# Four GNN layers on one core: where the pairs of edge ends and the chunk and run tables are made

## The chip, the cores and the metric

One core of one Trainium2 chip runs the kernel. The metric is the device time of one launch in microseconds (us), lower is better. The engines are named as in the profile: PE (TensorE), DVE (VectorE), ACT (ScalarE), POOL (GpSimd), SP (SyncE, which only issues DMAs and waits). SPq, ACTq and POOLq are DMA issues on those engines' queues.

## What is computed

Four graph layers run one behind the other over the same graph of 6250 nodes and 200000 edges, `src` and `dst`, with the edges sorted by `dst`. Behind each comes a residual and a layer norm:

```python
x = _layernorm(x + softmax_layer(x, edge_attr_64, src, dst))   # first pass over the edges
x = _layernorm(x + gcn_layer(x, edge_index, W1, b1, W2, b2))   # two neighbour sums
x = _layernorm(x + cgcnn_layer(x, edge_attr_128, src, dst))
x = _layernorm(x + pna_layer(x, edge_index, edge_attr_16))     # two layers
```

The first layer gathers `x[src]` for every edge, adds the edge's 64 features and takes a softmax-weighted sum over the edges of each node. The second (GCN) needs only, for each node, the sum of its neighbours' rows, twice:

```python
msg = h[s] * norm[:, None]
out = jax.ops.segment_sum(msg, d, num_segments=num_nodes)
```

## The kernel before

**Passes.** The kernel knows seven passes, `SOFT, GCN1, GCN2, STAT, MSG, PNA1, PNA2`. SOFT is the first pass over all edges. It treats them in NB = 196 blocks of 2 x 512 edges, in IT = 49 iterations of U = 4 blocks; iteration 0 and the last are written out, the others are a hardware loop on each engine (`Fori`). Each engine runs its own program in order, and semaphores tie them together.

**One block of SOFT.** POOL issues eight indirect DMAs that gather 128 rows of `x` each (`rows`, L620) with indices that DVE has copied to `idx_src` four blocks ahead (`copy_indices`, L1393). SP loads the edge features (`attr_load`, L382, issued once `columns` of two blocks before is done), stores zeros (`seed_work`) and loads masks. PE adds gathered rows and features into PSUM (`columns`, L782 and L785) and, further on, multiplies for the decays and the degrees. DVE runs three scans, compares and transposes (`soft_step`). ACT takes two exponentials and issues four DMAs that store the block's runs (`runs_out`, L1114); a buffer of runs is used again four blocks later. POOL may start block b+4 once `columns` of block b is done and its indices are there.

**Node phase.** Behind SOFT come `counts()`, then `pipeline(soft_merge, soft_out, scaled_table(1))`, mostly on DVE, then `node_phase_done()`, which raises `s_free`.

**GCN1.** The kernel builds the dense adjacency in 37 tiles (MT). Its DVE program, `neighbour_sums(GCN1)`, is in this order: `step_tables()`, `split_table()`, `keys(0)`, `run_tables()`, then the loop over tiles with `one_hots` (L1909). `step_tables` first clears two small pieces (`s_kl` to 1), waits for five loads by SP (L448 to L455: all of `dst`, all of `src`, each as 125 rows of 1600 numbers, and the last edge of each chunk of 128 edges as single 4-byte elements), makes the pair (key, low index) of every edge (L1863 to L1866, `s_kl` to 2), upon which SP stores the pairs to DRAM (`near_d`, 1.6 MB). It then makes the table of chunks (L1868 to L1887) with two rounds of small matmuls on PE (`count_chunks`), and raises `s_kl` to 3. `split_table` splits the node table into three bf16 parts (L1892 to L1895). `keys(0)` needs the first tile's pairs, which POOL fetches from `near_d` (`near_edges`, L644) when `s_free`, `s_kl` 3 and the stores are there. PE transposes them (L915), ACT copies them out (L1206), and only then can `one_hots` begin. `run_tables` (L1927 to L1949) makes small tables on where runs begin and end, with two rounds on PE (`run_ends`). POOL makes three iotas for these tables (L636 to L638).

The tables lie in `dlo` and `arena`, and their sums in PSUM bank `ph`: all three are in use while SOFT runs.

Of the kernel before, what the change touches and what calls it, by code (L numbers as in the profile page):

```python
# [17 lines left out]
N, E, F = 6250, 200000, 64  # L18
P = 128
# [5 lines left out]
U = 4  # L25
# [68 lines left out]
def gnn_kernel(nc, x, src, dst, ea128, ea16, ea64, W0, b0, W1, b1, W2, b2, fcw, fcb, bn1w, bn1b,  # L94
# [15 lines left out]
    with ctx:  # L110
# [55 lines left out]
        at_lo = arena[:, 0:CT * P // 2].bitcast(bf16).rearrange("p (t n) -> p t n", t=CT)  # L166
        at_hi = arena[:, 1024:1024 + CT * 20].bitcast(bf16).rearrange("p (t n) -> p t n", t=CT)[:, :, 0:MT]
        pos_i, pos_lo, pos_hi = (arena[:, 1600 + n * 20:1600 + n * 20 + CT] for n in range(3))
        held, behind = (arena[:, 1700 + n * 40:1700 + n * 40 + MT] for n in range(2))
# [7 lines left out]
        small_f = dlo[:, :, :].rearrange("p b n -> p (b n)").bitcast(f32)  # L177
# [164 lines left out]
        def _(sp):  # L342
# [98 lines left out]

            def adjacency_moves(p):

                if p == GCN1:
                    sp.wait_ge(s_free, 1)
                    sp.wait_ge(s_kl, 1)
                    by_row = lambda a: a.rearrange("(p n) -> p n", p=EQ)
                    sp.dma_start(dst_n, by_row(dst)).then_inc(s_nat, 16)  # L448
                    sp.dma_start(src_n, by_row(src)).then_inc(s_nat, 16)
                    full, left = (CT - 1) * P, CH - 1 - (CT - 1) * P  # L450
                    sp.dma_start(last_i[:, 0:CT - 1].unsqueeze(2), dst[0:full * P].rearrange("(t p k) -> p t k", p=P, k=P)[:, :, P - 1:P], allow_slow_non_contiguous=True)\
                      .then_inc(s_nat, 16)
                    sp.dma_start(last_i[0:left, CT - 1:CT], dst[full * P:(full + left) * P].rearrange("(p k) -> p k", k=P)[:, P - 1:P], allow_slow_non_contiguous=True)\
                      .then_inc(s_nat, 16)
                    sp.dma_start(last_i[left:left + 1, CT - 1:CT], dst[E - 1:E].rearrange("(a n) -> a n", a=1)).then_inc(s_nat, 16)  # L455
                    sp.wait_ge(s_kl, 2)
                    flat_d = near_d.rearrange("c n -> (c n)")
# [34 lines left out]
            for p in range(7):  # L492
# [15 lines left out]
                if p not in GCN:  # L508
# [16 lines left out]
                    if p == MSG:  # L525
# [3 lines left out]
                        for n in range(NB - 7, NB):  # L529
                            rows_store(n // U, n % U)  # L530
# [48 lines left out]
        def _(g):  # L579
# [85 lines left out]
            for p in range(7):  # L665
# [15 lines left out]
                else:  # L681
# [18 lines left out]
                    with g.Fori(1, IT) as i:  # L700
                        for u in range(U):
                            rows(p, i, u)
# [1426 lines left out]
```

## Time and profile before

| | us |
|---|---|
| median of 3 runs | 10502.92 (10498.28 to 10504.43) |
| the profiled execution | 10503.08 |
| its span | 10501.3 |
| SOFT, first gather to last transposes | about 43 to 2033 |
| node phase of SOFT | 2034 to 2210 |
| node phase's end to the first `one_hots` | 2209.7 to 2259.3 |
| GCN1's tiles | 2259 to about 2890 |

The profile is of one execution. Its span runs from the first to the last instruction; 1.8 us of the measured time lie outside. A row of the time line gives start, duration, engine, line, operation, output<-input with shape, how often, and in brackets how long the engine had been idle and what ended that.

### The profile page before, as it was taken

What the parts mean: (1) busy time and instruction counts of PE and PEld (TensorE: products, weight loads), DVE (VectorE), ACT (ScalarE), POOL (GpSimd) and SP (SyncE); (2) the same over time, 40 slices, a digit from 0 to 9 for tenths busy, and PEclk for the clock granted to TensorE, in tenths of its full rate; (3) what the DMA queues carried; (4) which work ended last, traced back from release to release, by engine and by line L of the source; (5) the groups of instructions that cost most, each with busy time, mean ns of one, the idle gap of its engine ahead of it and who ended that gap; (6) DMA issues with size and microseconds to landing.
All of it is one profiled execution on the core that took longest, in us unless ns stands there. A gap on an engine that the chain in (4) does not pass through costs nothing.

```text
span 10501.3 us, 124256 instructions
## 1 busy us (share of the span) xinstructions
PE 5546.5 (53%) x33999; PEld 4453.2 (42%) x33999; DVE 6573.3 (63%) x9196; ACT 2244.1 (21%) x3204; POOL 7162.2 (68%) x7048
## 2 busy tenths in 40 slices
PE   4666666549986666666644423333333433333333
PEld 3444444348885455554432223333333333333333
DVE  6777777789913555555579955555555555555556
ACT  1111111138800111111148811111111111111111
POOL 6777777616613777777767747777777577777774
PEclk8778777769998888888865555555555655555556
DMA  8777777625486777777756625555555355555552
GB/s 183 195 195 195 195 195 195 159 81 208 195 325 232 234 234 234 238 237 238 238 193 224 226 54 126 124 124 125 126 125 125 75 124 124 125 126 124 125 125 67
DMA packets 2347310, 1784.10 MB, mean 170 GB/s; under 512 B 1805829, under 2 KB 1977610, under 8 KB 2342282
## 3 DMA queue, kind: packets, MB, share of 16 engines
q1 hardware_dynamic: 828055, 930.52, 26.8%
q10 hardware_dynamic: 1303632, 566.52, 20.2%
q0 software_dynamic: 215456, 284.72, 11.7%
q8 instruction: 119, 1.95, 0.1%
q14 instruction: 48, 0.39, 0.0%
HBM read 921.34 MB, written 861.11 MB: 170 GB/s over the span
## 4 chain that ended last, share of the span: by engine, by line
POOL 54%; issue 21%; DVE 12%; PE 5%; ACT 4%; DMA 2%; SPq 1%; POOLq 0%; DVEq 0%; ACTq 0%
POOL arena L620 52%; DVE obuf L1909 3%; ACT arena L1131 2%; ACT arena L1133 2%; POOL feat L712 2%; PE ph L946 2%; PE pn L946 1%; DVE arena L1463 1%; DVE neg L1909 1%; DVE pos L1909 1%; DMA arena<-in_x_dram,idx_src 1%; DVE work L1452 0%; PE pn L782 0%; DVE arena L1491 0%; PE pn L785 0%
## 5 line engine op out<-in xcount | busy, mean ns | idle before, releaser
L620 POOL DMA_INDIRECT arena<-table_d,idx_src x3136 | 2959.1, 944 | 1121.5 <-issue 955.3
L784 PE MATMUL pn<-work,wblk 128*128 128x128 f32 x3136 | 1048.6, 438 | 2388.6 <-DMA arena<-table_d,idx_src 2388.6
L784 PEld LDWEIGHTS pn<-work,wblk 128*128 128x128 f32 x3136 | 837.4, 327 | 2527.2 <-issue 1844.2
L620 POOL DMA_INDIRECT arena<-in_x_dram,idx_src x1568 | 1496.3, 954 | 514.6 <-issue 471.0
L620 POOL DMA_INDIRECT arena<-tsrc_d,idx_src x1568 | 1479.6, 944 | 477.9 <-issue 477.6
L1393 DVE TENSOR_SCALAR idx_src<-src_all 128x8 int32 (+1 forms) x784 | 147.9, 190 | 2317.5 <-PE pn L785 1589.5
L785 PE MATMUL pn<-ident,arena 128*128 128x128 f32 x4704 | 1373.3, 391 | 0.0
L785 PEld LDWEIGHTS pn<-ident,arena 128*128 128x128 f32 x4704 | 1174.4, 306 | 0.0
L1491 DVE STREAM_TRANSPOSE arena<-work 128x512 f32<-128x512 f32 x1568 | 991.3, 680 | 98.2 <-DVE work L1452 98.2
L1452 DVE TENSOR_TENSOR_SCAN work<-keep,work,pn 128x512 f32<-128x512 bf16 x588 | 752.9, 1280 | 249.8 <-PE ph L797 205.2
L774 PE MATMUL pn<-work,weT 128*128 128x512 f32 x784 | 554.7, 797 | 664.3 <-DMA arena<-tsrc_d,idx_src 635.1
L782 PE MATMUL pn<-ident,attr 128*128 128x128 f32 x1568 | 417.1, 358 | 501.9 <-DMA arena<-in_x_dram,idx_src 490.4
L629 POOL TENSOR_SCALAR arena<-feat,bnsc,bnbi 128x512 f32<-128x512 f32 x392 | 496.9, 1275 | 225.2 <-DVE work L1572 96.2
L776 PEld LDWEIGHTS pn<-ident,arena 128*128 128x128 f32 x3136 | 510.2, 231 | 266.5 <-issue 266.5
L782 PEld LDWEIGHTS pn<-ident,attr 128*128 128x128 f32 x1568 | 332.3, 259 | 652.0 <-issue 558.4
L1124 ACT ACTIVATE work<-pe_ 128x1024 f32<-128x1024 f32 x196 | 200.7, 1024 | 1781.0 <-PE pe_ L755 1781.0
L1216 ACT ACTIVATE feat<-pn 128x784 bf16<-128x784 f32 x592 | 487.5, 825 | 121.8 <-PE pn L926 113.4
L776 PE MATMUL pn<-ident,arena 128*128 128x128 f32 x3136 | 498.9, 312 | 0.0
L1452 DVE TENSOR_TENSOR_SCAN work<-pe_,work 128x512 f32<-128x512 f32 x392 | 495.9, 1265 | 0.0
L1452 DVE TENSOR_TENSOR_SCAN work<-pos,work,pn 128x512 f32<-128x512 bf16 x392 | 492.2, 1256 | 0.0
L1452 DVE TENSOR_TENSOR_SCAN work<-neg,work,pn 128x512 f32<-128x512 bf16 x392 | 491.9, 1255 | 0.0
L774 PEld LDWEIGHTS pn<-work,weT 128*128 128x128 f32 x784 | 155.7, 247 | 709.3 <-issue 344.8
(402 smaller groups left out, 11153.9 us busy)
## 6 DMA issues: line engine op xcount, KB each, us to landing
runs_d<-arena ACTq DMA_DIRECT2D x2352, 192.0 KB
adj_d<-feat SPq DMA_DIRECT2D x37, 3136.0 KB, 10.8
seed_d<-nothing SPq DMA_DIRECT2D x392, 256.0 KB
arena<-seed_d SPq DMA_DIRECT2D x392, 256.0 KB, 6.7
attr<-in_edge_attr_dram SPq DMA_DIRECT2D x392, 256.0 KB
feat<-total_d SPq DMA_DIRECT2D x196, 512.0 KB
keep<-keep_d SPq DMA_DIRECT2D x588, 128.0 KB
feat<-adj_d SPq DMA_DIRECT2D x37, 1600.0 KB, 9.1
```

The lines of the kernel that those rows point to most:

```text
L620: g.indirect_dma_start(out=to, out_offset=None, in_=table, in_offset=bass.IndirectOffsetOnAxis(ap=idx, axis=0))\
L629: g.tensor_scalar(zbuf[:, u, part * BLK:(part + 1) * BLK], totals[:, u, part * BLK:(part + 1) * BLK], bnsc[:, part:part + 1], bnbi[:, part ...
L774: mm(to, weT[:, :], eT[:, s, h * BLK:(h + 1) * BLK], start=True, stop=False, skip_group_check=True)
L776: last = mm(to[:, j:BLK:J], gat[:, u, j, h, :], ident[:, :], start=False, stop=True, skip_group_check=True)
L782: mm(to, attr[:, u % 2, j * P:(j + 1) * P], ident[:, :], start=True, stop=False, skip_group_check=True)
L784: mm(to, wblk[:, PNA.index(p), j, :], feat_to[u], start=True, stop=False, skip_group_check=True)
L785: last = mm(to, gat1[:, u, j * P:(j + 1) * P], ident[:, :], start=(p in (GCN1, GCN2)), stop=True, skip_group_check=True)
L946: last = mm(to[:, j * 3 * F:(j + 1) * 3 * F], adj[:, m % 2, j * NT + w, :], tsp[:, w, :], start=(k == 0), stop=(w == NT - 1), skip_group_c ...
L1216: A(adj[:, m % 2, :, g * GROUP:(g + 1) * GROUP].rearrange("p k (b n) -> p k b n", b=2), pn[:, 2 * (k % 2):2 * (k % 2) + 2, 0:4 * KC].rearr ...
L1452: return SCAN(res[:, s, k, 1:BLK + 1], mask, data, res[:, 1 - s, k, BLK:BLK + 1], ALU.mult if mul else ALU.add, ALU.add if mul else ALU.mi ...
L1491: last = V.transpose(to[:, k, :, :], of.rearrange("p (m c) -> p m c", c=SQ))
L1909: last = TT(to.rearrange("p n (c d) -> p n c d", d=2), pairs[:, m % 2, k, n * HOT:(n + 1) * HOT, :].unsqueeze(2).broadcast_to([P, HOT, wid ...
```

## The change

`step_tables` is cut in two, `node_pairs` and the rest, and both go into the pass SOFT together with `run_tables`, the PE parts, the iotas and the loads and stores. DVE runs iterations 1 to 4 of SOFT written out and puts `node_pairs` behind iteration 2, `step_tables` behind 3, `run_tables` behind 4. PE puts `count_chunks` behind iteration 3 and `run_ends` behind 4. POOL's iotas stand behind iteration 2. SP issues the three element loads behind its iteration 1; ACT issues the loads of `dst` and `src` behind its iteration 1 and the stores of the pairs behind 3. The tables move from `dlo` and `arena` to `obuf`, and the sums from `ph` to a bank of `pt`; both are free in SOFT. In GCN1, one clearing of `earlier`, `split_table` and `keys(0)` stay ahead of the tiles. POOL's `near_edges` still waits for `s_free`.

```diff
-            def adjacency_moves(p):
+            def chunk_ends():
+                sp.wait_ge(s_kl, 1)
...
                 if p == GCN1:
-                    sp.wait_ge(s_free, 1)
-                    sp.wait_ge(s_kl, 1)
-                    sp.dma_start(dst_n, by_row(dst)).then_inc(s_nat, 16)
-                    sp.dma_start(src_n, by_row(src)).then_inc(s_nat, 16)
...
-                    sp.wait_ge(s_kl, 2)
-                    sp.dma_start(flat_d[0:2 * E].rearrange("(p n) -> p n", p=EQ), pair_n.rearrange("p n k -> p (n k)")).then_inc(s_nat, 16)
...
+                    elif p == SOFT:
+                        soft_moves(1)
+                        chunk_ends()
+                        with sp.Fori(2, IT) as i:
+                            soft_moves(i)
...
+            def step_indices():
                 g.wait_ge(s_kl, 1)
...
+                    if p == SOFT:
+                        for i in (1, 2):
+                            for u in range(U):
+                                rows(p, i, u)
+                        step_indices()
+                    with g.Fori(3 if p == SOFT else 1, IT) as i:
...
+                if p == SOFT:
+                    for i in range(1, 4):
+                        body(i, False)
+                    count_chunks()
+                    body(4, False)
+                    run_ends()
+                with pe.Fori(5 if p == SOFT else 1, IT - 1) as i:
...
+                if p == SOFT:
+                    body(p, 1, False)
+                    act.wait_ge(s_kl, 1)
+                    act.dma_start(dst_n, by_row(dst)).then_inc(s_nat, 16)
+                    act.dma_start(src_n, by_row(src)).then_inc(s_nat, 16)
+                    body(p, 2, False)
+                    body(p, 3, False)
+                    act.wait_ge(s_kl, 2)
+                    act.dma_start(flat_d[0:2 * E].rearrange("(p n) -> p n", p=EQ), pair_n.rearrange("p n k -> p (n k)")).then_inc(s_nat, 16)
+                    act.dma_start(flat_d[2 * E:2 * E + 3 * P].rearrange("(p n) -> p n", p=P), none_f).then_inc(s_nat, 16)
+                with act.Fori(4 if p == SOFT else 1, IT - 1) as i:
...
+            def node_pairs():
+                dve.wait_ge(s_nat, 16 * 5)
+                link(TS(hi_n, src_n, 7, None, ALU.logical_shift_right))
+                link(TS(src_n, src_n, P - 1, None, ALU.bitwise_and))
+                link(STT(pair_n[:, :, 0], dst_n, float(NT), hi_n, ALU.mult, ALU.add))
+                link(V.tensor_copy(pair_n[:, :, 1], src_n))
+                dve.sem_inc(s_kl, 1)
...
+                if p == SOFT:
+                    link(V.memset(last_i[:, CT - 1:CT], 1 << 20))
+                    link(V.memset(none_f, -1e6))
+                    dve.sem_inc(s_kl, 1)
+                    for i, tables in ((1, None), (2, node_pairs), (3, step_tables), (4, run_tables)):
+                        for u in range(U):
+                            step(p, i, u, False)
+                        if tables:
+                            tables()
+                with dve.Fori(5 if p == SOFT else 1, IT - 1) as i:
...
                 if p == GCN1:
-                    step_tables()
+                    link(V.memset(earlier, 0.0))
                     split_table()
                     keys(0)
-                    run_tables()
```

## Rows read from the trace of the kernel before

**Rows 1.** The page: head, and the chain that ended last by engine.
```profile
span 10501.3 us, 124256 instructions
...
POOL 54%; issue 21%; DVE 12%; PE 5%; ACT 4%; DMA 2%; SPq 1%; POOLq 0%; DVEq 0%; ACTq 0%
```

**Rows 2.** Busy time by stage, the stretch of SOFT; columns end with clock, DMA share, GB/s.
```profile
100.00:2030.00 1930.00, 1197.52 (x5579) 831.14 (x5577) 1456.36 (x2311) 314.91 (x482) 1452.12 (x1525) 0.79 0.74 196
```

**Rows 3.** Waits in SOFT, 100 to 2020: us in total, times, longest.
```profile
DVE feat L1475 <- PE pn L785: 473.6, 96, 10.9
...
POOL arena L620 <- DVE idx_src L1393: 6.1, 20, 0.3
```

**Rows 4.** Time line of DVE, node phase's end to the first one-hots.
```profile
2209.98 0.06 DVE L1855 MEMSET dlo<- 128x1 int32 x1 [0.28 <-DVE tab L1779]
...
2225.57 0.18 DVE L1860 TENSOR_SCALAR dlo<-dlo 128x13 int32<-128x13 int32 x1 [15.40 <-DMA dlo<-in_dst_dram]
...
2226.20 0.99 DVE L1863 TENSOR_SCALAR feat<-feat 125x1600 int32<-125x1600 int32 x1
...
2228.25 1.82 DVE L1865 SCALAR_TENSOR_TENSOR feat<-feat 125x1600 f32<-125x1600 int32 x1
...
2232.30 1.89 DVE L1872 TENSOR_TENSOR arena<-iota,arena 128x1664 bf16<-128x1664 bf16 x1
...
2239.09 3.42 DVE L1892 CAST arena<-tab 128x3136 bf16<-128x3136 f32 x1
...
2253.03 0.29 DVE L1901 TENSOR_SCALAR arena<-arena,dlo 128x128 f32<-128x128 f32 x1
...
2259.29 1.22 DVE L1909 TENSOR_TENSOR obuf<-arena,iota 128x2048 bf16<-128x2048 bf16 x1
```

**Rows 5.** Time line of PE and ACT in the same stretch.
```profile
2253.38 0.70 PE L915 MATMUL pe_<-ident,arena 128*128 128x128 f32 x2 [16.30 <-DVE arena L1901]
...
2254.11 0.60 ACT L1206 ACTIVATE arena<-pe_ 128x512 bf16<-128x512 f32 x1 [45.83 <-PE pe_ L915]
```

**Rows 6.** The line L644 of POOL: its gathers' time to landing.
```profile
DMA to landing us min/median/max: 2.7/2.8/3.5
```

**Rows 7.** Time line of POOL: the largest of the three iotas.
```profile
2210.59 0.25 POOL L638 IOTA dlo<- 128x128 f32 x1
```

**Rows 8.** Time line, DVE and POOL beside each other ahead of SOFT's first block.
```profile
61.07 1.79 DVE L1417 TENSOR_TENSOR pos<-feat 128x1568 bf16<-128x1568 int32 x1
61.63 2.04 POOL L620 DMA_INDIRECT arena<-in_x_dram,idx_src  x1 [0.30 <-issue]
...
63.98 1.62 POOL L620 DMA_INDIRECT arena<-in_x_dram,idx_src  x1 [0.31 <-issue]
...
64.51 0.98 DVE L1424 TENSOR_SCALAR feat<-feat 128x1568 int32<-128x1568 int32 x1
...
65.91 1.72 POOL L620 DMA_INDIRECT arena<-in_x_dram,idx_src  x1 [0.31 <-issue]
```

**Rows 9.** Groups of instructions from 0 to 188.6: gathers and index copies so far.
```profile
L620 POOL DMA_INDIRECT arena<-in_x_dram,idx_src x115 | 111.6, 970 | 71.7 <-DVE idx_src L1393 38.7 <-issue 32.9
...
L1393 DVE TENSOR_SCALAR idx_src<-src_all 128x8 int32 (+1 forms) x17 | 3.2, 205 | 0.0
```

**Rows 10.** Time line in SOFT's iteration 0: DVE after a stall, and POOL.
```profile
115.56 0.15 DVE L1475 COPY feat<-feat 128x1 f32<-128x1 f32 x1 [10.87 <-PE pn L785]
...
115.56 0.94 POOL L620 DMA_INDIRECT arena<-in_x_dram,idx_src  x1 [0.30 <-issue]
```

**Rows 11.** Time line of SP and PE: features of one block issued, and used.
```profile
129.92 1.46 SPq L382 DMA_DIRECT2D attr<-in_edge_attr_dram  x2
...
142.50 0.38 PE L782 MATMUL pn<-ident,attr 128*128 128x128 f32 x2
```

**Rows 12.** Time line of SP: the element loads behind the loads of dst and src.
```profile
2211.49 10.49 SPq L453 DMA_DIRECT2D dlo<-in_dst_dram  x1
```

**Rows 13.** DMA queues, 2211 to 2226 (loads): packets, MB, share of 16 engines.
```profile
q1 hardware_dynamic: 1853, 1.61, 33.0%
```

More of the change, by code:

```diff
@@ L165, in gnn_kernel @@
         firsts, earlier, joint = (arena[0:MT, spare + n * P:spare + (n + 1) * P] for n in (2, 3, 4))
[L166 to L169, printed above, removed]
+        at_lo = obuf_f[:, 0:CT * P // 2].bitcast(bf16).rearrange("p (t n) -> p t n", t=CT)
+        at_hi = obuf_f[:, 1024:1024 + CT * 20].bitcast(bf16).rearrange("p (t n) -> p t n", t=CT)[:, :, 0:MT]
+        pos_i, pos_lo, pos_hi = (obuf_f[:, 1600 + n * 20:1600 + n * 20 + CT] for n in range(3))
+        held, behind = (obuf_f[:, 1700 + n * 40:1700 + n * 40 + MT] for n in range(2))
         EP = E // EQ
@@ new lines, in step_tables @@
+            def step_tables():
+                dve.wait_ge(s_c, 19)
+                link(TS(last_i, last_i, 1, None, ALU.logical_shift_right))
+                link(V.tensor_copy(last_c, last_i))
+                link(TT(last_c, last_c, chunk_c, ALU.add))
+                link(V.tensor_copy(pos_i.bitcast(i32), last_c))
+                for part, op, by in ((pos_lo, ALU.bitwise_and, P - 1), (pos_hi, ALU.logical_shift_right, 7)):
+                    link(TS(part.bitcast(i32), pos_i.bitcast(i32), by, None, op))
+                    link(V.tensor_copy(part, part.bitcast(i32)))
+                link(TT(at_lo, iota[:, :].unsqueeze(1).broadcast_to([P, CT, P]), pos_lo.unsqueeze(2).broadcast_to([P, CT, P]), ALU.is_equal))
+                link(TT(at_hi, iota[:, 0:MT].unsqueeze(1).broadcast_to([P, CT, MT]), pos_hi.unsqueeze(2).broadcast_to([P, CT, MT]), ALU.is_equal))
+                dve.sem_inc(s_pick, 1)
+                dve.wait_ge(s_used, 1)
+                link(V.tensor_copy(held, pt[:, 0, 0:MT]))
+                dve.sem_inc(s_pick, 1)
+                dve.wait_ge(s_used, 2)
+                link(V.tensor_copy(behind, pt[:, 0, 128:128 + MT]))
+                link(SCAN(cpos, ones[:, 0:MT], behind, 0.0, ALU.mult, ALU.add))
+                link(TT(cpos, cpos, behind, ALU.subtract))
+                link(TT(cpos, cpos, pt[:, 0, 64:64 + MT], ALU.add))
+                link(TT(cpos, cpos, held, ALU.subtract))
+                link(V.tensor_copy(cidx, cpos))
+                dve.sem_inc(s_kl, 1)
+                link(TT(blk_of, step_p, cpos, ALU.subtract))
+                link(TS(key0, blk_of, -float(KC), None, ALU.mult))
```

140 lines of the change are left out of this document (50 added, 90 removed).

## The prediction

> **What bounds the kernel now.** I read the page first [rows 1]: the span is 10501.3 us, and over half of the chain that ended last is POOL. Then the busy time by stage [rows 2]: in SOFT, POOL is busy 1452 of 1930 us and DVE 1456, so these shares don't tell which of the two sets the pace. The waits do [rows 3]: DVE waited 473.6 us for PE's columns, which wait for gathers, while POOL waited for DVE's index copies for 6.1 us in all and never above 0.3 us. So SOFT goes at the pace of POOL: eight gathers a block, each 0.94 us with 0.30 us of issue behind it [rows 10], which is 1.25 us a gather and 10.0 us a block. DVE has some 473.6 / 193 = 2.4 us a block to spare there. Last I read the stretch between the node phase and the tiles of GCN1 on DVE's time line [rows 4]. It is one chain: two clearings at 2209.98, 15.40 us of waiting for the loads, the pairs, the chunk tables, at 2239.09 the split of the node table, at 2253.03 `keys(0)`, then the run tables, and at 2259.29 the first `one_hots`. Nothing else runs there that this could hide behind. Behind it come the tiles, on DVE without pause.
>
> **What is removed from this path.** From 2209.98 to 2239.09 stands `step_tables`: 29.1 us, of which 15.4 wait for loads [rows 4]. All of it goes. The clearing of `earlier` comes ahead of the split instead and costs about 0.3 us (as much as `keys(0)`, 0.29). `split_table`, 13.9 us from 2239.09 to 2253.03, stays and is now the first thing. `run_tables` stood between `keys(0)` and the first `one_hots`: 2259.29 - 2253.03 = 6.3 us. It covered the path from `keys(0)` over PE (transposes from 2253.38) and ACT (copy from 2254.11, 0.60 us, so done at 2254.71) [rows 5]. That cover goes, and what shows is 2254.71 - 2253.03 = 1.7 us. So 4.6 us are saved, not 6.3. Sum: 29.1 + 4.6 - 0.3 = 33.4 us.
>
> **What is late next.** `keys(0)` needs the first tile of pairs. POOL may fetch it as soon as `s_free` is up, since the stores and the third step of `s_kl` are far in the past. Its gather took 2.7 to 3.5 us to land [rows 6]. That lies within the 13.9 us of the split, so it costs nothing; without that cover it would cost 3.5 us. PE and ACT wait only for `keys(0)`. The tiles keep their period, since no instruction in them changes.
>
> **What is added to SOFT, on POOL.** POOL is the bound there, so each of its microseconds counts in full. The three iotas: at most 0.25 us each [rows 7], plus issue; I take 0.6 us (bounds 0.5 and 1.7, the latter with 0.30 of issue for each and a step of the same size between kinds of work). POOL's wait for `s_kl` 1 is for clearings of two iterations before, and costs nothing. The second item isn't in the code: wide DVE work beside gathers slows them. Ahead of SOFT's first block DVE ran a two-input comparison of 1.79 us and four one-input operations of about 0.98 us, and the three gathers in that time took 2.04, 1.62 and 1.72 us instead of 0.94 [rows 8]. That is 2.56 us lost for 1.79 + 4 x 0.98 = 5.7 us of wide DVE work, or 0.45 us for each. The change brings three operations of 0.99, one of 1.82 and one of 1.89 us of this kind [rows 4] into SOFT: 6.7 us, so 3.0 us on POOL. Bounds: 0 if each falls where POOL needs nothing, 6.7 if each stops it for its whole length. I take 3.0, since the nearest row has the same kinds and sizes. The other forty or so are of 0.2 us and like the index copies that POOL passes already. Together 3.6 us, bounds 0.5 and 8.4.
>
> [...]
>
> **What is added to SOFT, on DVE.** `node_pairs` is 3 x 0.99 + 1.82 = 4.8 us, 4.9 with its gaps, the chunk tables about 8.5 us (the rest of 2225.57 to 2239.09), the run tables about 6 us, in gaps of one iteration (40 us). DVE recovers 2.4 us a block, 9.6 us between two of them, more than each costs. The lead that it has: at 188.6 it has copied 17 blocks' indices, while POOL has begun 115 gathers, which is block 14.4 [rows 9]. Counting from 0, block 16 is ready 1.7 blocks or 17 us ahead of need. 8.5 us of lateness are hidden. If that cover were gone, all 19 us would be on the path. A row shows the cover at work: in iteration 0 DVE stood still for 10.87 us, and POOL went on with 0.30 us between gathers [rows 10].
>
> **What is added to the queues.** On SP the three element loads stand behind iteration 1 and ahead of the features of block 8. There SP issued at 129.92 what PE used at 142.50 [rows 11], 12.6 us of room, and behind this still the lead of DVE. Before, one of these loads held SP for 10.49 us [rows 12]; I read this as standing behind the large loads of `dst` and `src` on the same queue, which now go by ACT. Bounds on SP 1 and 10.5 us; both fit in the 12.6. Their cost is nothing. On ACT the loads of `dst` and `src` stand ahead of the stores of block 8 and of the exponentials of block 10 behind them, which DVE needs. They move 1.6 MB with 33.0% of 16 engines busy [rows 13], that is some 5 of 16 engines, for 13 us. ACT's next issue may be held so long: 0 to 13 us on ACT, of which its idle time takes some 5, since it works little in SOFT (315 of 1930 us [rows 2]). So DVE may be up to 8 us late, then 4.9 for `node_pairs`: 13 of 17 us of lead. The store of the pairs is as large and meets the chunk tables: 8 + 8.5 = 16.5, less what DVE recovers between. Cost taken 0, upper bound in a rival. DVE waits for these loads only behind block 11, some 30 us after their issue; before, they took 15.4.
>
> **The sum.** 33.4 - 3.6 = 29.8 us less than the profiled execution's 10503.1 us (span 10501.3 plus 1.8 outside; the median of the runs, 10502.9, is the same within their spread): 10473.
>
> **The rivals.** *Shut out in full.* POOL loses the whole 6.7 us of wide work, plus 0.6: 33.4 - 7.3 = 26.1, giving 10477. For it: one gather grew by 1.10 us under one operation. Against: 2.56 of 5.7 us. [...]
> *The lead is used up.* The delays on ACT and SP add to the tables before DVE has recovered. Worked out: 13 (ACT) + 4.9 + 13 + 8.5 = 39.4 us, and with ACT's idle time counted for nothing and half of the expected recovery (1.2 us x 12 blocks = 14.4) a lateness of 25 against 17 us of lead: POOL stalls 8 us, giving 10481. For it: ACT feeds DVE. Against: the 10.87 us that vanished.
> *Bulk transfers dam ACT's queue, ending slower.* The place is the two issues on ACT. DMA engines are 74% busy in SOFT [rows 2]. If the five engines give a 13 us transfer only the 26% left, it takes 13 / 0.26 = 50 us. ACT and DVE stand, and each of two transfers costs 50 - 17 = 33 us on POOL: 66 - 29.8 = 36 us slower, 10539. The change ends slower from 32 us for each hold (twice 32 - 17 makes 30). [...]
> [...]
> *It doesn't do what it says.* Something that the trace can't show, such as code written out four times where there was a loop, or a slow first fetch in GCN1, takes the gain: 10500.
>
> **How the numbers follow.** Forecast 0.71, shut out in full 0.09, lead used up 0.10, dammed 0.05, not as it says 0.05. The forecast's own range is 10503.1 - 33.4 + 0.5 to + 8.4, less and plus some 2 us for chance meetings of gathers and DVE work in 1568 gathers: 10468 to 10480. With the lead used up in part, the range is 10467 to 10486; above it lie about 0.12, below it 0.05. A measurement can tell 0.2%, or 21 us, from no change: faster means below 10482. The forecast and the second case are faster nearly always, the third in half of its cases: 0.84. Slower are the dammed case and a part of the last: 0.06. The same: 0.10.
>
> **What would show it.** Right: DVE goes from the last product of the node phase over one clearing to the split (L1892 before) at once, with about 16 us to the first `one_hots` instead of 49.3 (2259.29 - 2209.98); SOFT ends 3 to 4 us later, with two to five gathers of 1.6 us or more near 190 to 270 us; POOL never waits long for index copies. Wrong: a POOL wait of several us for DVE in the first 300 us (lead used up), ACT issues of over 10 us (dammed), or POOL's fetch landing after the split.

## Result, and the profile after

The changed kernel takes 10470.83 us (median of 9 runs, 10466.45 to 10477.8), the kernel before in the same comparison 10500.87 us (9 runs, 10497.29 to 10505.7): a ratio of 0.9972, interval 0.9963 to 0.9981. That is 30.0 us faster by the medians and 32.3 us by the two profiled spans. The prediction said 10473, 29.8 us less.

The page of the changed kernel, its head and the engines of the chain that ended last, answers to [rows 1]:

```profile
span 10469.0 us, 123991 instructions
...
POOL 53%; issue 21%; DVE 13%; PE 5%; ACT 4%; DMA 2%; SPq 1%; POOLq 0%; ACTq 0%; DVEq 0%
```

It looks like the page of before. A change of 0.3% isn't read from shares, but by setting the same instruction in both time lines side by side (us from the start of the span to its start, or to its end where the row says so):

| the same instruction | before | after | difference | gained or lost since the line above |
|---|---|---|---|---|
| first gather of SOFT | 42.68 | 42.18 | -0.5 | |
| last gather of SOFT, its end | 2016.68 | 2021.27 | +4.6 | +5.1 |
| first gather of the runs | 2040.20 | 2045.93 | +5.7 | +1.1 |
| first clearing behind the node phase | 2209.98 | 2215.88 | +5.9 | +0.2 |
| first `one_hots` of GCN1 | 2259.29 | 2231.80 | -27.5 | **-33.4** |
| last `one_hots` of GCN1 | 2885.33 | 2857.14 | -28.2 | -0.7 |
| last gather of STAT, its end | 5335.22 | 5306.91 | -28.3 | -0.1 |
| first operation of MSG on POOL | 5377.56 | 5344.63 | -32.9 | **-4.6** |
| end of the span | 10501.3 | 10469.0 | -32.3 | +0.6 |

So three entries matter: SOFT costs some 5 to 6 us, the stretch ahead of GCN1 gives 33.4, and 4.6 us come from a place that the change doesn't touch.

The stretch ahead of GCN1, DVE's time line of the changed kernel (start, length, engine, line, operation, in brackets the wait ahead of it and what ended it); it answers to [rows 4]:

```profile
2215.88 0.17 DVE L2000 MEMSET arena<- 37x128 f32 x1 [0.29 <-DVE tab L1875]
2216.08 3.42 DVE L1952 CAST arena<-tab 128x3136 bf16<-128x3136 f32 x1
...
2230.02 0.29 DVE L1961 TENSOR_SCALAR arena<-arena,obuf 128x128 f32<-128x128 f32 x1
2231.80 1.23 DVE L1969 TENSOR_TENSOR obuf<-arena,iota 128x2048 bf16<-128x2048 bf16 x1 [1.48 <-ACT arena L1220]
```

and POOL's fetch of the first tile of pairs in the same time line:

```profile
2216.01 0.95 POOL L649 DMA_INDIRECT arena<-near_d,obuf  x1 [101.15 <-DVEq L1887]
```

One clearing, the split of the node table, `keys(0)`, then 1.48 us of waiting for PE's transposes and ACT's copy, then the comparisons: 2231.80 - 2215.88 = 15.9 us, where before it was 49.3 [rows 4]. With `keys(0)` itself this is 1.78 us (2231.80 - 2230.02), the cover that the run tables had given, which the prediction counted as 1.7. POOL issues its fetch at the very start of the split; its gathers on this line land 2.7 us behind their issue, so it is there long before `keys(0)`.

SOFT, the waits of DVE and POOL from 100 to 2020 us (us in total, times, longest), against [rows 3]:

```profile
DVE feat L1501 <- PE pn L795: 451.2, 96, 9.7
...
POOL arena L622 <- DVE idx_src L1419: 9.8, 32, 0.3
...
DVE work L1528 <- ACT pe_ L1160: 6.6, 2, 6.1
```

DVE waits 22 us less for PE, since it has some 19 us more work and 6.1 us of a new wait for ACT; POOL's longest wait for index copies is still 0.3 us. What POOL lost, it lost inside its gathers: summed over all 1568, what each took above 0.944 us is 20.9 us in the changed kernel and 16.1 in the kernel before, 4.8 of the 5.1 us. Time line of the changed kernel, DVE and POOL beside each other, at `node_pairs`, at the comparison of the chunk tables, and at the iotas; it answers to [rows 7] and [rows 8]:

```profile
164.89 0.95 POOL L622 DMA_INDIRECT arena<-in_x_dram,idx_src  x1 [0.30 <-issue]
...
166.49 0.96 POOL L622 DMA_INDIRECT arena<-in_x_dram,idx_src  x1 [0.16 <-issue]
...
192.95 0.95 DVE L1610 TENSOR_SCALAR feat<-feat 125x1600 int32<-125x1600 int32 x1
193.94 0.99 DVE L1611 TENSOR_SCALAR feat<-feat 125x1600 int32<-125x1600 int32 x1
194.96 1.82 DVE L1612 SCALAR_TENSOR_TENSOR feat<-feat 125x1600 f32<-125x1600 int32 x1
196.82 1.00 DVE L1613 CAST feat<-feat 125x1600 f32<-125x1600 int32 x1
...
193.32 1.73 POOL L622 DMA_INDIRECT arena<-in_x_dram,idx_src  x1 [0.30 <-issue]
195.35 2.58 POOL L622 DMA_INDIRECT arena<-in_x_dram,idx_src  x1 [0.30 <-issue]
...
235.64 1.89 DVE L1626 TENSOR_TENSOR obuf<-iota,obuf 128x1664 bf16<-128x1664 bf16 x1
...
236.75 1.61 POOL L622 DMA_INDIRECT arena<-in_x_dram,idx_src  x1 [0.30 <-issue]
```

Beside `node_pairs` two gathers took 1.73 and 2.58 us instead of 0.94: 2.4 us lost for 4.8 us of wide work. Beside the comparison one took 1.61: 0.7 us for 1.9. Together 3.1 us. The three iotas (165.85 to 166.33) stand between two gathers that start 1.60 us apart instead of 1.25: 0.35 us.

Some 2 us of SOFT's loss are in neither. They lie where the tables were put, in blocks 8 to 23: there the gathers' excess is 6.4 us, against 0.5 in the kernel before. Of it 3.1 us are the named operations, and 3.3 us stand in ten gathers that began beside the block's own comparison (L1540, L1514 in the kernel before), where the kernel before has two such gathers with 0.4 us.

The queues in the same time line (SPq and ACTq are issues; the three of SP are the element loads, L1333 and L1334 the loads of `dst` and `src`, L1128 the stores behind them), with what DVE then waited for; it answers to [rows 12]:

```profile
127.73 2.05 SPq L446 DMA_DIRECT2D obuf<-in_dst_dram  x1
129.83 1.15 SPq L448 DMA_DIRECT2D obuf<-in_dst_dram  x1
131.02 0.26 SPq L450 DMA_DIRECT2D obuf<-in_dst_dram  x1
...
157.43 0.90 ACTq L1333 DMA_DIRECT2D feat<-in_dst_dram  x1
158.36 1.74 ACTq L1334 DMA_DIRECT2D feat<-in_src_dram  x1
...
161.26 15.06 ACTq L1128 DMA_DIRECT2D runs_d<-arena  x3
...
177.57 0.69 DVE L1528 TENSOR_TENSOR work<-pn,work 128x512 f32<-128x512 f32 x1 [6.11 <-ACT pe_ L1160]
```

SP is held for 3.5 us, none of it by the element load that had taken 10.49 us [rows 12]. ACT is held for 15.1 us by three stores queued behind the two loads, and DVE is late by 6.1 us.

### The profile page after: what moved, and what is told of

Read it like the earlier page. It is cut to its first block, busy times and chain, and to the rows that moved or that the text cites. A ratio compares the mean times of both kernels' runs of the same rounds, so it can differ in the third digit from the quotient of the medians.

```text
span 10469.0 us, 123991 instructions
## 1 busy us (share of the span) xinstructions
PE 5542.5 (53%) x33999; PEld 4447.3 (42%) x33999; DVE 6576.6 (63%) x9196; ACT 2244.5 (21%) x3204; POOL 7180.1 (69%) x7048
## 3 DMA queue, kind: packets, MB, share of 16 engines
q1 hardware_dynamic: 827521, 927.32, 26.9%
## 4 chain that ended last, share of the span: by engine, by line
POOL 53%; issue 21%; DVE 13%; PE 5%; ACT 4%; DMA 2%; SPq 1%; POOLq 0%; ACTq 0%; DVEq 0%
POOL arena L622 51%; DVE obuf L1969 3%; ACT arena L1145 2%; ACT arena L1147 2%; POOL feat L722 2%; PE ph L956 2%; PE pn L956 1%; DVE arena L1489 1%; DVE neg L1969 1%; DMA arena<-in_x_dram,idx_src 1%; DVE pos L1969 1%; DVE work L1478 1%; DVE arena L1517 1%; PE pn L792 1%; PE pn L795 0%
## 5 line engine op out<-in xcount | busy, mean ns | idle before, releaser
L1517 DVE STREAM_TRANSPOSE arena<-work 128x512 f32<-128x512 f32 x1568 | 991.4, 680 | 97.9 <-DVE work L1478 97.9
## 6 DMA issues: line engine op xcount, KB each, us to landing
adj_d<-feat SPq DMA_DIRECT2D x37, 3136.0 KB, 10.8
```

What stands on the lines that cost most here:

```text
L1517: last = V.transpose(to[:, k, :, :], of.rearrange("p (m c) -> p m c", c=SQ))
```

## Experiments

The theory is that of the prediction: (a) the gain is the work taken off the stretch ahead of GCN1, microsecond for microsecond, less the cover that goes; (b) its price is paid inside POOL's gathers, about 0.45 us for each of wide DVE work; (c) holds of ACT and DVE cost nothing as long as they stay under DVE's lead of some 15 us. The rivals: POOL is shut out for the whole length of such work; the price goes by the kind of operation, and a two-input comparison costs clearly less; the lead is used up; a bulk transfer dams the queue for about 50 us.

The experiments ran on two other chips, whose kernel before gave 10549.46 us (10521.2 to 10566.53) and 10535.36 us (10531.64 to 10546.6), mostly through slower tiles in GCN1 (651 us in `t_after`, some 660 us in the later traces on both, against 625 us in the first trace of the changed kernel). Whole times are therefore set against others of the same chip only, and mechanisms are read from stretches. `t_before` and `t_after` are the two kernels unchanged, on the first of these chips.

> The kernel before once more, unchanged, for a second trace. Between the two traces on hand three stretches differ: SOFT's last gather is 4.6 us later after the change, the stretch from the node phase to the first one-hots is 33.4 us shorter, and from the last gather of STAT to the first affine of MSG it is 4.6 us shorter (5335.2 to 5377.6 before, 5306.9 to 5344.6 after). Theory A (the last one is chance from execution to execution): this trace has the STAT to MSG stretch somewhere between 36 and 43 us, not tied to 42.4. Theory B (the change made it shorter): it is 42.4 again, within 0.5 us. Both expect 49.3 us from the first clearing (2209.98) to the first one-hots.

> The changed kernel once more, unchanged, for a second trace. Theory A expects the STAT to MSG stretch to differ from the first trace's 37.7 us by a us or more, theory B expects 37.7 again. For SOFT: if the loss of 4.6 to 5.9 us is from the moved work, then gathers beside the pairs' operations again take 1.6 to 2.6 us and the ones there lose 2.4 us together, and ACT's store behind the loads of dst and src is again held for 13 to 16 us; what is left over (some 2 us) is from chance meetings and may be anything from 0 to 3.

They gave 10533.43 and 10490.98 us, one run each, so their difference of 42 us is not to be taken as the effect. By stretches: from the clearing to the first `one_hots` 49.4 and 15.9 us; from the first gather of SOFT to the end of the last 1979.64 us after the change against 1974.08, 5.6 us more; from STAT to MSG 42.3 and 37.6 us. All three entries of the table above appear a second time, and all three with nearly the same size. For the third this is what theory B of the expectations says, that the change made it shorter; the further traces below speak against it in the main.

**The gain, put back in two steps.** `run_back` puts the run tables back behind `keys(0)`, with PE's part of them; `tables_back` puts the chunk tables back ahead of the split as well. Pairs, loads and stores stay in SOFT. The edit of `tables_back`, without the moves on PE:

```diff
-                    for i, tables in ((1, None), (2, node_pairs), (3, step_tables), (4, run_tables)):
+                    for i, tables in ((1, None), (2, node_pairs), (3, None), (4, None)):
...
                     link(V.memset(earlier, 0.0))
+                    step_tables()
                     split_table()
                     keys(0)
+                    run_tables()
```

> run_tables and run_ends go back to their place between keys(0) and the first one-hots; all else stays as changed. By my sum run_tables covers the way of the first keys over PE and ACT there, so the stretch from the clearing of earlier to the first one-hots grows from 15.9 us by 4.6, to 20.5 us. The rival, that its whole 6.3 us show, expects 22.2; a rival by which the way over PE and ACT sets the start anyway expects 15.9. SOFT's last gather moves by less than 1 us, since run_tables has no wide operation.

> step_tables and run_tables and their PE parts go back to GCN1; only the pairs, all loads and the stores stay in SOFT. By my sum, of the 33.4 us the 15.4 of waiting and the 4.9 of the pairs stay gained, and 8.6 + 4.6 = 13.2 us come back: 29 us from the clearing of earlier to the first one-hots, and a time some 12.5 us above the changed kernel, near 10483, which is 17 us under the kernel before (ratio 0.9983). The rival, that the fetch of the first tile, no longer covered, comes late too: POOL can fetch once the chunk table is there, 8.8 us in, and lands within the split, so this rival would need 32 us or more.

Time line of DVE in `run_back`:

```profile
2214.04 0.17 DVE L2000 MEMSET arena<- 37x128 f32 x1 [0.29 <-DVE tab L1875]
...
2230.41 0.20 DVE L1648 COPY obuf<-pn 128x37 f32<-128x37 f32 x1 [1.50 <-PE pn L980]
...
2234.18 1.22 DVE L1969 TENSOR_TENSOR obuf<-arena,iota 128x2048 bf16<-128x2048 bf16 x1
```

and in `tables_back`:

```profile
2216.62 0.17 DVE L2000 MEMSET arena<- 37x128 f32 x1 [0.30 <-DVE tab L1875]
...
2225.29 3.42 DVE L1952 CAST arena<-tab 128x3136 bf16<-128x3136 f32 x1
...
2245.23 1.22 DVE L1969 TENSOR_TENSOR obuf<-arena,iota 128x2048 bf16<-128x2048 bf16 x1
```

The stretch takes 20.1 us in the first and 28.6 us in the second, against 15.9 in `t_after`: 4.2 us for the run tables and 8.5 us for the chunk tables. The remaining 20.8 us to the 49.4 of `t_before` are the pairs and the wait for their loads. So each part gives what its rows say, and the run tables, 5.8 us long in `run_back` (2228.39 to 2234.18), are worth 4.2 because some 1.5 us of them had covered the way over PE and ACT. Both stretches are within 0.4 us of what was expected. SOFT's last gather came 1.3 us sooner than in `t_after` in `run_back`, where less than 1 us was expected, and 2.0 later in `tables_back`: one trace of SOFT is no more exact than that. In whole times `run_back` gave 10499.52 us in one run, and `tables_back` 10533.57 us (10 runs, 10512.7 to 10558.89), a ratio of 0.9989 (0.9976 to 1.0001) to the kernel before (0.9985 by the two medians alone). With the pairs alone moved, the change is thus no longer told from nothing in this measurement, though the trace still shows its 20.8 us.

**What wide DVE work costs a gather.** Four kernels add one piece of work without use to each of SOFT's blocks from iteration 5 on, some 170 times, on data in SBUF, into a part of `feat` that SOFT doesn't use; nothing of the original work is left out.

```diff
 +                if p == SOFT:
+                    dve.wait_ge(s_nat, 16 * 7)
                 with dve.Fori(5 if p == SOFT else 1, IT - 1) as i:
                     for u in range(U):
                         step(p, i, u, False)
+                        if p == SOFT:
+                            TS(feat_f[0:EQ, 3 * EP:4 * EP].bitcast(i32), src_n, 7, None, ALU.logical_shift_right)
```

That is `wide_ts`; the wait, once ahead of the loop, is for the stores of the pairs, so that nothing writes over them. `wide_tt` has in its place a comparison of two inputs of 960 columns, `wide_red` a sum over 960 columns, and `ts_cut` the work of `wide_ts` in 8 pieces of 200 columns. Before they ran I had put `wide_ts` at 77 us more in SOFT, against 170 us if each piece shuts POOL out for its whole length (172 x 0.99) and 0 to 5 us if it costs the gathers nothing; `wide_tt` at the same 77 us, with clearly less as the rival; `wide_red` at less than 5 us, against as much as `wide_ts` if gathers are slowed because DVE is busy or late; and `ts_cut` at 10 to 40 us if a gather waits only for the end of the piece that it meets, against as much as `wide_ts` or more if all of DVE's time in such work counts.

> The changed kernel with one more DVE operation behind every block of SOFT's loop (172 blocks): the shift of node_pairs, 125x1600 int32, one input, 0.99 us, into a part of feat that is free there. DVE has 2.4 us a block to spare, so DVE itself makes nothing late. My price of 0.45 us on POOL per us of wide DVE work expects 172 x 0.99 x 0.45 = 77 us more between the first and the last gather of SOFT. [...]

> [...] My price made no difference between kinds of wide work: 77 us more in SOFT. [...]

> As wide_ts, but the added operation is a sum over 125x960 with one SBUF input and 125 numbers out (about 1.0 us). [...]

> As wide_ts, but the same shift is cut into eight pieces of 125x200, about 0.13 us each, so a gather can be shut out only for the rest of a piece. [...]

Groups by line and shape, from 280 to 1990 us (count, busy us, mean ns of one, idle us ahead of them), POOL's gathers in `t_after`:

```profile
L622 POOL DMA_INDIRECT arena<-in_x_dram,idx_src x1359 | 1296.3, 954 | 414.2 <-issue 410.9 <-DVE idx_src L1419 3.4
```

the gathers and the added work in `wide_ts`:

```profile
L622 POOL DMA_INDIRECT arena<-in_x_dram,idx_src x1293 | 1316.3, 1018 | 394.3 <-issue 393.9 <-DVE idx_src L1419 0.3
...
L1699 DVE TENSOR_SCALAR feat<-feat 125x1600 int32<-125x1600 int32 x162 | 159.4, 984 | 0.0
```

in `wide_tt`:

```profile
L622 POOL DMA_INDIRECT arena<-in_x_dram,idx_src x1289 | 1318.5, 1023 | 392.9 <-issue 392.9
...
L1699 DVE TENSOR_TENSOR feat<-feat 125x960 f32<-125x960 int32 x161 | 179.2, 1113 | 0.0
```

in `wide_red`:

```profile
L622 POOL DMA_INDIRECT arena<-in_x_dram,idx_src x1342 | 1301.2, 970 | 409.3 <-issue 408.7 <-DVE idx_src L1419 0.6
...
L1699 DVE TENSOR_REDUCE feat<-feat 125x1 f32<-125x960 f32 x168 | 185.9, 1107 | 0.0
```

and in `ts_cut`:

```profile
L622 POOL DMA_INDIRECT arena<-in_x_dram,idx_src x1334 | 1304.2, 978 | 406.8 <-issue 405.9 <-DVE idx_src L1419 0.9
...
L1700 DVE TENSOR_SCALAR feat<-feat 125x200 int32<-125x200 int32 x1336 | 284.9, 282 | 0.0
```

In the same 1710 us POOL gets through fewer gathers, and its waits for DVE stay below 4 us, so all of the difference is in the gathers themselves. One comes every 1710 / 1359 = 1.258 us in `t_after` and every 1710 / 1293 = 1.322 us in `wide_ts`: 0.064 us more for each of 1293, or 83 us, for 159.4 us of added work, 0.52 us for each. The same working gives 0.49 for the two-input comparison, 0.12 for the sum and 0.11 for the cut work. From the first gather of SOFT to the last, the four take 88.8, 97.2, 23.1 and 33.9 us longer than `t_after`; by the prediction's price of 0.45 the first would have been 77, shut out in full 170, and without any effect on the gathers 0 to 5. Whole times, one run each: 10604.24, 10604.69, 10535.75 and 10551.33 us, with 10548.75 us for the kernel before beside them. That one is too loose to read a price from.

`wide_tt` came out as the price without kinds has it, and against its rival. The comparison with two inputs slows the gathers nearly as much as the one-input operation, 0.49 us against 0.52 for each of its microseconds. `ts_cut` lies within its 10 to 40 us, though its pieces took 0.28 us each and not the 0.13 expected. The sum over columns, which I expected to cost under 5 us, has 23 us beside it, and that forecast was wrong. The runs show the time that the gathers lose, not what in the chip takes it.

Where these microseconds lie, the gathers of blocks 24 to 187 tell, if each one's excess over 0.944 us is put down to the DVE operations that run in its first quarter of a microsecond:

| us of excess | `t_after` | `wide_ts` | `wide_tt` | `wide_red` | `ts_cut` |
|---|---|---|---|---|---|
| the added work | | 40 | 72 | 0.4 | 6.3 |
| the kernel's own comparison (L1540, 0.67 and 0.36 us a block) | 13 | 20 | 31 | 32 | 36 |
| its transposes (L1517) | 0.3 | 34 | 0 | 0.4 | 0.4 |
| all gathers | 13 | 96 | 103 | 34 | 44 |

The 34 us at the transposes in `wide_ts` are the added work too: they are 78 gathers in which the added operation began 0.2 to 0.6 us behind the gather's start, and each lost 0.42 to 0.46 us. In `wide_tt` 45 gathers met the comparison so late, and none lost anything; why the two kinds differ in this isn't shown. So the added work itself costs about 0.46 us for each of its microseconds with one input (74 of 159), 0.40 as a comparison (72 of 179), and nearly nothing as a sum or in pieces of 0.28 us. That DVE's time alone does it, whatever the operation, is ruled out by the sum and within `t_after` as well: the 134 gathers that began in the scans of L1502, of 1.27 us each, and the 157 in two-input operations with one input in PSUM (L1508, L1528) have no excess.

The rest is the kernel's own comparison, and it can cost more without being met more often. In `wide_red` 79 gathers began in its larger part, in `t_after` 82; but on the mean 0.46 us of it were left in the one and 0.24 in the other, and the gathers lost 0.35 and 0.14 us. (In `ts_cut` it was 117 gathers with 0.35 us left and 0.30 lost.) A gather that began with 0.45 to 0.6 us left lost 0.4 us in every one of these traces, one with under 0.15 us left 0.04 to 0.14. So a gather is held for about the rest of the comparison in which it begins, and the added work, by its length, changed the places at which they begin. That last step is argued: no run holds the phase fixed.

**DVE's lead.** `bunched` runs all tables in one go behind iteration 4, 19 us of DVE work instead of 4.9, 8.5 and 6, and has PE's parts and ACT's stores there too. `hold_twice` doubles the loads on ACT's queue: two more of the same size, into unused parts of `feat`, and DVE waits for all four. The edits, for `bunched` DVE's part alone:

```diff
-                    for i, tables in ((1, None), (2, node_pairs), (3, step_tables), (4, run_tables)):
+                    for i, tables in ((1, ()), (2, ()), (3, ()), (4, (node_pairs, step_tables, run_tables))):
```

```diff
                     act.dma_start(src_n, by_row(src)).then_inc(s_nat, 16)
+                    for n, of in ((3, dst), (4, src)):
+                        act.dma_start(feat_f[0:EQ, n * EP:(n + 1) * EP].bitcast(i32), by_row(of)).then_inc(s_nat, 16)
```

> node_pairs, step_tables and run_tables stand one behind the other behind iteration 4, with no block between them; ACT's store of the pairs and PE's two parts move there too. DVE is then 19 to 20 us late at once, where the changed kernel is 5 to 9 us late three times. My reading of the lead (block 24's indices lie 15 us ahead of POOL's need at that point) expects POOL to wait for DVE's index copy once, for 4 to 6 us, and SOFT's last gather 4 to 6 us later than in the changed kernel (2021.3). The rival, that the lead is no limit of this kind (POOL waits for nothing, or stalls for the whole 19 us), expects 0 or 19.

> ACT issues the loads of dst and src twice (the second pair into the free place of the pairs), so the transfers ahead of block 8's stores are twice as long. In the changed kernel ACT was held 15.1 us and DVE waited 6.1 us for it, and nothing of it reached POOL. The rival dammed queue said that POOL stalls by the hold less the lead. Expected now: ACT held for 28 to 32 us, DVE waits 18 to 22 us behind block 9, POOL waits once for 3 to 7 us (20 less a lead of 15 to 17), and SOFT's last gather comes 3 to 7 us later than 2021.3. If a hold of this size is absorbed too, the lead was counted too small.

Waits from 100 to 2020 us in `bunched`:

```profile
DVE work L1529 <- ACT pe_ L1160: 8.7, 2, 7.8
POOL arena L622 <- DVE idx_src L1420: 7.0, 16, 2.5
```

and in `hold_twice`:

```profile
DVE work L1530 <- ACT pe_ L1160: 21.1, 3, 17.8
POOL arena L622 <- DVE idx_src L1421: 12.5, 23, 3.9
```

with ACT's issues behind the loads, from its time line:

```profile
161.25 6.90 ACTq L1128 DMA_DIRECT2D runs_d<-arena  x1
168.18 18.67 ACTq L1128 DMA_DIRECT2D runs_d<-arena  x3
```

Counted from the time lines as in [rows 9], POOL started the first gather of block 16 in the changed kernel 11.5 us after its indices stood, and that of block 20, the least behind the moved work, 9.0 us. In `bunched` the lead is used up at block 24, where POOL has its one stall: a gather begins after 2.5 us of waiting, 0.8 us behind its indices. In `hold_twice` ACT is held for 25.6 us and DVE for 17.8, and POOL stalls twice, a gather at 196.54 us beginning after 2.15 us and one at 210.96 after 3.94. So POOL saw nothing of the first 15 or so microseconds of lateness in either, and stalled for what came behind them. The stalls are smaller than the 4 to 6 and 3 to 7 us expected, and so are the hold on ACT (25.6 us for 28 to 32) and the wait of DVE (17.8 for 18 to 22); `hold_twice` has two stalls where one was expected. On the whole of SOFT, first gather to last, `bunched` takes 2.1 us more than `t_after`, about its stall, and `hold_twice` 2.0 us more, less than its two stalls, which are 1.8 and 3.6 us over the usual gap. Where `hold_twice` won the rest back, these single traces don't settle; chance meetings are of this size. One run each gave 10510.58 and 10508.55 us.

**A kernel made from what was learned.** `tuned` cuts `node_pairs` into 8 pieces and the comparison of the chunk tables into 13, and puts `keys(0)` ahead of the last operation of the split, which it doesn't need, so that this covers the way over PE and ACT.

```diff
-                link(TS(hi_n, src_n, 7, None, ALU.logical_shift_right))
...
+                for c in range(0, EP, 200):
+                    s = slice(c, c + 200)
+                    link(TS(hi_n[:, s], src_n[:, s], 7, None, ALU.logical_shift_right))
...
                 link(V.tensor_copy(parts[1], rest))
+                if first:
+                    first(0)
+                    link(V.memset(earlier, 0.0))
                 link(TT(parts[2], rest, parts[1], ALU.subtract))
```

> The changed kernel with what the runs point to: node_pairs in eight pieces and the wide comparison of the chunk table in 13 (short instructions shut a gather out for less), and in GCN1 keys(0) ahead of the last quarter of the split, so that its way over PE and ACT is covered. Expected: the gathers beside the pairs and the tables lose under 1 us together instead of 3.1, and from the node phase's end to the first one-hots it is 14.4 us instead of 15.9: 3 to 4 us less in all, near 0.9969 of the kernel before, which the times can't tell from the changed kernel, but the stretches of the trace can. Rival: the pieces cost as much on POOL as the whole operations did, then only 1.5 us.

Time line of DVE in `tuned`:

```profile
2208.10 3.42 DVE L1955 CAST arena<-tab 128x3136 bf16<-128x3136 f32 x1 [0.24 <-DVE tab L1878]
...
2218.47 0.29 DVE L1967 TENSOR_SCALAR arena<-arena,obuf 128x128 f32<-128x128 f32 x1
...
2222.49 1.22 DVE L1975 TENSOR_TENSOR obuf<-arena,iota 128x2048 bf16<-128x2048 bf16 x1
```

The stretch is now 14.4 us, as forecast. Gathers that begin from 190 to 200 us lose 0.2 us together and those from 230 to 245 us nothing, where the changed kernel lost 2.8 and 0.7 us in its first trace and 1.6 and 1.0 in `t_after`. The last gather of SOFT ends 2014.81 us into the span, 6.5 us sooner than in either of them; only 3 us of this is the price that was cut, the rest is fewer and later meetings with L1540 (in blocks 24 to 187 9.7 us of excess in `tuned`, 13 in `t_after`; in blocks 8 to 23 0.9 against 2.5). The pieces have a price of their own, on DVE: the pairs take 10.8 us there instead of 4.9 and the chunk tables 10.9 instead of 8.7, and POOL starts the first gather of block 16 only 3.5 us behind its indices and that of block 20 only 2.0, where the changed kernel had 11.5 and 9.0. A little more of such work would have reached POOL. It takes 10501.41 us (6 runs, 10496.1 to 10507.54) against 10535.36 us for the kernel before: 0.9967 (0.9954 to 0.9979). The changed kernel has 0.9972 (0.9963 to 0.9981), so the two aren't told apart.

**The 4.6 us between STAT and MSG.** Nothing of the change is there. The chain that ended last, in order of time, in the kernel before (start, length, what), then busy time with PE's granted clock (the third number from the end) in 9 us from 1 us behind the end of the last gather:

```profile
5334.27 5.32 DMA arena<-tsrc_d,idx_src
5339.64 2.07 PE pn L774 x2
5341.71 1.71 PE pn L776 x8
...
5336.22:5345.22 9.00, 5.58 (x22) 4.07 (x23) 2.58 (x5) 0.00 (x0) 0.00 (x0) 0.62 0.32 86
```

and the same in the changed kernel:

```profile
5305.96 2.56 DMA arena<-tsrc_d,idx_src
5308.56 1.13 PE pn L784 x2
5309.69 0.89 PE pn L786 x8
...
5307.91:5316.91 9.00, 4.64 (x28) 3.45 (x28) 7.83 (x10) 0.00 (x0) 0.00 (x0) 1.00 0.43 117
```

The 4.6 us are of two kinds. The matmuls that follow the landing (5.59 us before, from 5339.64 to 5345.23; 3.77 after) are 1.8 us shorter, and this goes with the clock: eight matmuls take 1.71 us in the one, at a granted clock of 0.50, and 0.89 in the other, at 1.00. The other 2.8 us are the landing of the last gather, with PE idle: it was in 4.4 us behind the gather's end before and 1.6 us after, and PE started at once. The clock fell in the kernel before, from 1.00 to 0.50, 1.4 us behind the end of the last gather, when PE had been idle for 3.0 us; in the changed kernel PE's pause was 1.45 us and it did not fall. The pause alone doesn't decide: it was 2.5 us in `tuned` and in `wide_ts`, and the clock fell in the first only. All thirteen traces, by the two parts:

| traces | granted clock in these 9 us | end of STAT's last gather to PE's restart, us | restart to the end of its matmuls, us | to the first operation of MSG, us |
|---|---|---|---|---|
| before, `t_before` | 0.62 | 4.4, 3.9 | 6.5, 7.0 | 42.3, 42.3 |
| `tables_back`, `run_back`, `bunched` | 0.62 | 2.5, 2.7, 2.6 | 7.6, 7.3, 7.4 | 41.4, 41.3, 41.3 |
| `tuned`, `ts_cut` | 0.81 | 2.5, 2.9 | 6.3, 6.3 | 40.3, 40.7 |
| `wide_ts`, `wide_red`, `wide_tt` | 1.00 | 2.5, 2.5, 2.7 | 4.6, 4.6, 4.6 | 38.5, 38.7, 38.9 |
| after, `t_after`, `hold_twice` | 1.00 | 1.7, 1.7, 1.6 | 4.6, 4.6, 4.6 | 37.7, 37.6, 37.6 |

The last column is the sum of the two before it and some 31.4 us that are the same in all. So the clock at this place is worth 1.7 to 3.0 us and the landing up to 2.8. `bunched` has all of the work moved, `run_back` and `tables_back` a part, with the same code in STAT, and they keep all but 1 us of the 42.3: most of the 4.6 us doesn't come from the moved work as such. The 1 us may: all eleven kernels with the pairs in SOFT land within 2.9 us, and the two without in 3.9 and 4.4. Why the changed kernel had the short landing and the high clock in both of its traces and the kernel before neither isn't settled.

## Why the prediction was right, step by step

- **What comes off the path.** 29.1 + 4.6 - 0.3 = 33.4 us: measured 33.4, and by parts 8.5 us for the chunk tables, 4.2 for the run tables (4.6 in the sum), 20.8 for pairs and loads. Reading the run tables at 4.6 instead of 6.3, for the cover that they gave, was confirmed: the wait for ACT shows with 1.48 us, and `tuned` wins it back.
- **What is late next.** Nothing: the fetch of the pairs starts with the split and the tiles follow without a new wait (626.0 us from first to last `one_hots` before, 625.3 after).
- **POOL: the iotas.** 0.6 us in the sum, 0.35 measured. Over-sized.
- **POOL: wide work.** 3.0 us in the sum, 3.1 found beside the named operations in the first trace; `t_after` has 2.6 in the same two windows. The price of 0.45 per us, taken from five operations ahead of SOFT [rows 8], is 0.52 and 0.49 over some 160 operations each; without what the added work did to the kernel's own comparison it is 0.46 and 0.40. The upper bound, shut out in full, falls: it would have cost 159 us in `wide_ts`, not 83.
- **SOFT as a whole** is the term that was mis-sized: 3.6 us forecast, 5.1 measured to its last gather and 5.9 to the end of the node phase. Of this 3.1 and 0.35 are the named costs. The rest, about 2 us, is of the size that the prediction gave to chance meetings of gathers and comparisons, but it isn't spread over SOFT as chance would have it: in the first trace 2.8 us more than before stand beside the kernel's own comparison in blocks 8 to 23 alone. The step that had it wrong is the one by which the moved work costs POOL only beside itself; it also shifts DVE's comparison against the gathers, and the sum has no term for that. Over blocks 24 to 187, past all the moved work, the changed kernel took 0.6 us less than the kernel before in the first traces (1647.9 and 1648.5) and 2.8 us more on the other chip (1650.2 and 1647.4), and there chance is the word. SOFT's end 3 to 4 us later, named as a sign of being right, did not come; the three gathers of 1.6 us or more did.
- **DVE's lead.** It held, with 9.0 us to spare at the least behind the moved work. Of the 19 us of added work none reached POOL but through its gathers. `bunched` and `hold_twice` show the point where it would: at about 15 us of lateness at once, close to the 17 counted.
- **SP's queue.** Bounds of 1 and 10.5 us, measured 3.5. The reading that the 10.49 us [rows 12] were a wait behind the large loads was right.
- **ACT's queue.** 0 to 13 us on ACT, up to 8 on DVE. Measured 15.1 on ACT, just over the bound, and 6.1 on DVE. Issues of over 10 us on ACT were named as a sign of the dammed queue; the sign came, over three stores together, and its cost did not.
- **The rival of the dam** falls in its size. The transfer takes 15 us in place of 50, and twice of it 25.6. The transfers came through in about the time that their size gives [rows 13], although the engines were 74% busy [rows 2]: from 157 to 177 us of the changed kernel their queue (q10, ACT's by the megabytes) had 39.6% of the engines' time, the other two 26.9% and 12.6%, where the same loads alone had 33.0%. The chance of 0.05 that I gave it was an estimate of mine; nothing measured before the change showed how queues divide the engines.
- **The rival of the used-up lead** is the mechanism seen in `hold_twice`, with holds twice as long; the changed kernel doesn't reach it.
- **It doesn't do what it says** falls: code written out four times shows no cost in the table.
- **What the prediction didn't have.** The 4.6 us between STAT and MSG, a shorter landing and a higher clock. They hide that SOFT cost 2.3 us more than forecast. Without them the span would have been 10469.0 + 4.6 = 10473.6 us and the time, with the 1.8 us outside, 10475: still inside the forecast's own range of 10468 to 10480. That the median came within 2.2 us of the forecast owes something to this chance.

## What to carry to other kernels

Work of 29 us that stands alone between two phases is worth its full length when it is moved into a phase in which its engine has slack, if the engine that sets the pace there is charged for what the moved work does to it: here about half a microsecond for each microsecond of wide DVE work beside GpSimd's gathers, and in SOFT as a whole 34 us instead of 89 once the same work is cut into pieces of about 0.3 us, though the pieces keep DVE busy for 285 us instead of 159 and so use up its lead. Count the lead of the moved work's engine at the place of insertion, and spread the work so that no piece of it, with the queues held beside it, exceeds that lead. Work put beside others' work also shifts it: look whether operations that were there before now meet at a worse moment. And look ahead for what the moved work had covered: part of its length will show up as a wait.

## What the runs showed of the hardware that was not expected

- A DVE comparison with two inputs in SBUF slows GpSimd's gathers nearly as much as a one-input operation: 0.49 us in all for each of its microseconds (161 of 1.11 us), against 0.52 (162 of 0.98 us); by what stands beside the added work itself, 0.40 and 0.46.
- A gather is slowed by the comparison only if it begins in it, and then for about the rest of it (0.4 us with 0.45 to 0.6 us left; 45 gathers that had begun 0.2 to 0.6 us before it in `wide_tt` lost nothing). The one-input operation also slowed gathers that had begun 0.2 to 0.6 us before it, by 0.42 to 0.46 us.
- The same work in 8 pieces of 0.28 us has 6.3 us of slowing beside its 1336 pieces, while the 162 whole ones have some 74 us, although the pieces are 285 us long together and the whole ones 159.
- A comparison of 0.67 and 0.36 us a block that the kernel always had costs 13 us in SOFT's blocks 24 to 187 in `t_after`, 9.7 in `tuned`, and over 30 when other work shifted it.
- Three small stores stood 15.1 us behind two loads of 0.8 MB each on one queue, and 25.6 us behind four (there four stores).
- In the hand-over from STAT to MSG, a granted clock of 0.62 instead of 1.00 over 9 us goes with 1.8 to 3.0 us more in PE's last matmuls, and the landing of the last gather took from 1.6 to 4.4 us; what decides either isn't settled.
